# Head-wise sums of squares as two one-pass products of high and low parts, behind the next chunk's key products

**Profiler page.** How to read it: one execution, slowest core, us unless ns; L and a number is a source line. 1 busy time by engine, 2 the same in 40 slices (tenths; PEclk the granted TensorE clock), 3 DMA queues, 4 the chain that set the end, 5 groups by cost and what they waited for, 6 DMA issues and landing times.

```text
span 114.2 us, 2342 instructions
## 1 busy us (share of the span) xinstructions
PE 105.7 (93%) x811; PEld 79.9 (70%) x811; DVE 76.2 (67%) x271; ACT 62.5 (55%) x125; POOL 40.6 (36%) x74
## 2 busy tenths in 40 slices
PE   6989898999999999799999999999999999999930
PEld 6778487776667687564667766666669999998830
DVE  3998819898475959462675718496298475756892
ACT  4753678673284686949671126323367656555340
POOL 6475000005031343413059941535035563030551
PEclk9999999999999999999999999999999999999999
DMA  2974600001210000000000000000000000303014
GB/s 60 265 206 136 183 25 0 6 0 46 48 37 13 3 6 0 0 6 0 0 0 3 0 0 0 9 0 0 0 0 0 0 6 0 92 0 92 0 52 132
DMA packets 7514, 4.07 MB, mean 36 GB/s; under 512 B 1840, under 2 KB 7056, under 8 KB 7504
## 3 DMA queue, kind: packets, MB, share of 16 engines
q1 hardware_dynamic: 6752, 3.73, 11.9%
q10 hardware_dynamic: 752, 0.21, 0.9%
HBM read 2.49 MB, written 1.05 MB: 31 GB/s over the span
## 4 chain that ended last, share of the span: by engine, by line
PE 81%; DVE 6%; issue 5%; ACT 3%; DMA 3%; POOLq 1%; POOL 1%; DVEq 0%
PE banks L597 9%; PE banks L557 9%; PE banks L538 8%; PE banks L531 8%; PE banks L462 4%; PE banks L439 4%; PE banks L384 4%; PE banks L400 3%; PE banks L492 3%; PE banks L583 3%; PE banks L585 3%; PE banks L410 3%; PE banks L480 3%; PE banks L373 3%; DMA gk_in<-in_L_attn_Wgk_dram 3%
## 5 line engine op out<-in xcount | busy, mean ns | idle before, releaser
L838 ACT ACTIVATE hid<-banks,b_col,alpha 128x512 f32<-128x512 f32 x16 | 12.2, 777 | 7.6 <-PE banks L585 7.6
L557 PEld LDWEIGHTS banks<-w_down,act_T 128*128 128x128 f32 (+1 forms) x96 | 12.4, 191 | 5.6 <-issue 3.9
L1129 DVE TENSOR_TENSOR act_T<-banks,gate_s 128x512 f32<-128x512 f32 (+1 forms) x12 | 8.1, 686 | 11.8 <-PE banks L538 7.1
L294 POOL TENSOR_SCALAR_AFFINE_SELECT att<-att 128x256 f32<-128x256 f32 x16 | 6.0, 410 | 26.7 <-ACT att L765 26.7
L808 ACT ACTIVATE gate_s<-banks 128x512 f32<-128x512 f32 (+1 forms) x12 | 7.0, 593 | 12.5 <-PE banks L531 12.5
L597 PEld LDWEIGHTS banks<-bin2T,hid 128*128 128x128 f32 x96 | 12.4, 191 | 0.9
L557 PE MATMUL banks<-w_down,act_T 128*128 128x128 f32 (+1 forms) x96 | 12.6, 276 | 0.2 <-DVE act_T L1129 0.2
L597 PE MATMUL banks<-bin2T,hid 128*128 128x128 f32 x96 | 12.6, 275 | 0.0
L531 PE MATMUL banks<-nT,w_gu 128*128 128x512 f32 (+1 forms) x24 | 12.3, 593 | 0.0
L538 PE MATMUL banks<-nT,w_gu 128*128 128x512 f32 (+1 forms) x24 | 12.3, 592 | 0.0
L347 POOL TENSOR_TENSOR ln_rs<-ln_ve,minus_half 128x1 f32<-128x1 f32 (+1 forms) x7 | 5.3, 756 | 12.5 <-DVE ln_ve L1173 12.5
(11 more groups left out here) (133 smaller groups left out, 225.4 us busy)
## 6 DMA issues: line engine op xcount, KB each, us to landing
xs<-_attn_hidden_states_dram SPq DMA_DIRECT2D x8, 128.0 KB, 3.3
out_dram<-xh SPq DMA_DIRECT2D x3, 256.0 KB, 2.3
w_in<-in_L_ffn_w_dram SPq DMA_DIRECT2D x2, 256.0 KB, 3.4
k_up<-qk SPq DMA_DIRECT2D x12, 32.0 KB, 2.0
out_dram<-xh SPq DMA_DIRECT2D x3, 64.0 KB, 1.7
gu_in<-in_L_attn_W_gate_dram SPq DMA_DIRECT2D x1, 176.0 KB, 3.1
gu_in<-in_L_attn_W_up_dram SPq DMA_DIRECT2D x1, 176.0 KB, 3.0
w_down<-in_L_attn_W_down_dram SPq DMA_DIRECT2D x2, 64.0 KB, 2.4
```

Source lines behind the costliest of these rows:

```text
L557: ins = pe.matmul(down_ps[c % 2][:, cols(t)], act_T[0:IW[j], n % 3, cols(t)], w_down[0:IW[j], j, :], start=(j == 0 and t == 0), stop=(j == ...
L838: act.activation(hid[:, n % 4, :], hid_ps[n % 3], ACT.Gelu, bias=b1_col[:, j:j + 1], scale=alpha1[:, j:j + 1]).then_inc(S["hid_ok"], 1)
L1129: dve.tensor_tensor(act_T[0:IW[j], n % 3, :], up_ps[n % 2][0:IW[j], :], gate_s[0:IW[j], n % 2, :], ALU.mult).then_inc(S["act_ok"], 1)
```

**Timings so far.**

| what | value |
|---|---|
| time of the profiled execution | 115.92 us |
| its span in the trace | 114.2 us |
| TensorE matmuls busy | 105.7 us (93%) |
| VectorE busy | 76.2 us (67%) |
| ScalarE busy | 62.5 us (55%) |
| GpSimd busy | 40.6 us (36%) |
| TensorE's share of the chain that ended last | 81% |
| share of the sums of squares in that chain, 26 to 60 us | 9.6% |
| granted TensorE clock, mean | 0.999 |
| last chunk: end of the gate multiply, end of the sum of squares | 49.52 us, 51.25 us |
| hidden layer, one-pass products: starts of high, low, high, low | 85.14, 85.45, 85.69, 85.92 us |

**Reference program.**

```python
def _rms(x, w):
    return x * jax.lax.rsqrt(jnp.mean(x * x, axis=-1, keepdims=True) + EPS) * w

q, k, v = (h @ Wq, h @ Wk, h @ Wv)
glog = jax.nn.log_sigmoid(h @ Wgk1 @ Wgk2 + bgk2) / GATE_NORMALIZER
o = _gla_chunk(q, k, v, glog, NUM_HEADS)
g_out = (h @ Wg).reshape(o.shape)
o = _rms(o, gnorm_w) * (g_out * sigmoid(g_out))     # mean over the 32 values of one head
attn_out = o.reshape(x.shape[0], x.shape[1], -1) @ Wo
x2 = attn_out + x
```

**Change tried.** The squares (`o_sq`, float32) are split in two tiles of the one-pass float32 type: VectorE copies them with rounding to `sq_hi`, and GpSimd subtracts this from the squares to get `sq_lo`. TensorE multiplies both with a copy of the block matrix of ones in that type and adds them up in the same PSUM bank. VectorE's copy stands behind the gate multiply of the same chunk, GpSimd's subtraction behind the chunk's masks (and behind `scale_x2` from the third chunk on). TensorE takes the sum of squares of chunk c behind the key-value products of chunk c+1, and that of the last chunk where it was.

```diff
+        same_ones = sb("same_ones", [P, P], F32R)
+        sq_hi = sb("sq_hi", [P, 2, CH], F32R)
+        sq_lo = sb("sq_lo", [P, 2, CH], F32R)
...
+            def low_squares(c):                                   # GpSimd
+                pool.wait_ge(S["sqhi_ok"], c + 1)
+                if c >= 2:
+                    pool.wait_ge(S["ssq_pe"], c - 1)
+                pool.tensor_tensor(sq_lo[:, c % 2, :], o_sq[:, c % 2, :], sq_hi[:, c % 2, :].bitcast(F32), ALU.subtract)\
+                    .then_inc(S["sqlo_ok"], 1)
+
             for c in range(NC):
                 mask(c, 0)
                 mask(c, 1)
                 if c >= 2:
                     scale_x2(c - 2)
+                low_squares(c)
...
             def sum_squares(c):                                   # TensorE
-                pe.wait_ge(S["osq_ok"], c + 1)
-                if c == 0:
+
+                pe.wait_ge(S["sqhi_ok"], c + 1)
+                if c == 0:
+                    pe.wait_ge(S["ones_ok"], 1)
                     pe.wait_ge(S["qk_ok"], NC)
                 if c >= 1:
                     pe.wait_ge(S["oln_ok"], c)
-                pe.matmul(ssq_ps, same_head[:, :], o_sq[:, c % 2, :], start=True, stop=True).then_inc(S["ssq_pe"], 1)
+                pe.matmul(ssq_ps, same_ones[:, :], sq_hi[:, c % 2, :], start=True, stop=False)
+                pe.wait_ge(S["sqlo_ok"], c + 1)
+                pe.matmul(ssq_ps, same_ones[:, :], sq_lo[:, c % 2, :], start=False, stop=True).then_inc(S["ssq_pe"], 1)
...
             for c in range(NC):
                 key_values(c)
+                if c >= 1:
+                    sum_squares(c - 1)
...
                     scores(c + 1)
                 else:
                     gate(0)
-                sum_squares(c)
+                    sum_squares(c)
...
             def square_o(c):                                      # ScalarE
                 act.wait_ge(S["o_pe"], c + 1)
                 if c >= 2:
-                    act.wait_ge(S["ssq_pe"], c - 1)
+                    act.wait_ge(S["sqlo_ok"], c - 1)
...
+            def high_squares(c):                                  # VectorE
+                if c >= 2:
+                    dve.wait_ge(S["ssq_pe"], c - 1)
+                dve.tensor_copy(sq_hi[:, c % 2, :], o_sq[:, c % 2, :]).then_inc(S["sqhi_ok"], 1)
...
             prepare_o()
+            dve.tensor_copy(same_ones[:, :], same_head[:, :]).then_inc(S["ones_ok"], 1)
             for c in range(NC):
                 mask(c, 0)
                 mask(c, 1)
...
                 gated(c)
+                high_squares(c)
                 if c >= 1:
                     residual(c - 1)
```

More of the change, by code:

```diff
@@ L193, in gla_block_and_binary_ffn @@
         S = {}
-        for name in ("eps_ok", "ident_ok", "consts_zero", "up_to_ok", "same_zero", "dsum_ok",
+        for name in ("eps_ok", "ident_ok", "consts_zero", "up_to_ok", "same_zero", "ones_ok", "dsum_ok",
                      "causal_ok", "att_zero", "keT_zero", "gk1T_ps", "gk1T_ok", "gkw_ps", "w_qk_ok", "w_v_ok", "w_z_ok",
@@ L200, in gla_block_and_binary_ffn @@
                      "v_ok", "v_act", "zb_ok", "zna_ok", "ze_ok", "zl_ok", "glog_ok", "dec_pe", "dec_ok", "qk_pe", "qk_ok", "k_ok",
-                     "kT_pe", "keT_ok", "s_pe", "attd_ok", "raw_ok", "attp_ok", "kv_pe", "carry_ok", "state_ok", "o_pe", "osq_ok", "ogs_ok", "ssq_pe",
+                     "kT_pe", "keT_ok", "s_pe", "attd_ok", "raw_ok", "attp_ok", "kv_pe", "carry_ok", "state_ok", "o_pe", "osq_ok", "sqhi_ok", "sqlo_ok", "ogs_ok", "ssq_pe",
                      "oln_ok", "ors_ok", "og_ok", "wo_pe", "x2_ok", "x2sqd_ok", "x2sqa_ok", "x2ln_ok", "x2ve_ok", "x2rs_ok", "x2rs3_ok", "n_ok",
```

**Forecast.** The loop was taken to be bound by GpSimd's mask releasing the output products, with TensorE full behind the last chunk. Terms summed to plus 1.8 us, taken as 1.4 on 116.98: 118.4 us, range 116.6 to 120.1.

**After the run.** The edit cost 2.1% of the run time.

The changed kernel took 118.5 us (median of 11 runs, 118.15 to 120.25) where the kernel before took 116.48 us in the same comparison. The ratio is 1.0213, with a 95% interval of 1.0164 to 1.0262: slower, by 2.0 us, and the interval lies on both sides of 2%.

A forecast was written before the change was run, and what follows sets the result against it.

The forecast's parts named there:

- A product that fills a wait buys nothing when it gets cheaper: Chunk loop: GpSimd's mask releases the output products, so a sum of squares some 0.4 us cheaper buys nothing.
- First chunk, plus 1.1 us: VectorE's copy to 32.95, GpSimd's subtraction to 34.25, where the mask began at 33.16 before: plus 1.1 us.
- Second and third chunk, plus 0.2 us each: Copy to 37.9, subtraction to 39.2 against the mask's 39.03 before: plus 0.2 us in each chunk.
- Last chunk, plus 0.35 us: Subtraction ends at 51.3, second product about 51.6 against 51.25, nothing else ahead of it in TensorE's order: plus 0.35 us.
- Some may be absorbed by small gaps: Sum of the chunk terms, plus 1.8 us, taken as 1.4 us because small gaps may absorb some.

**Why the prediction was right, and which of its steps were not.**

The prediction was plus 1.4 us on 116.98, to 118.4 us; measured were plus 2.0 us, from 116.48 to 118.5 us (ratio 1.0213, 1.0164 to 1.0262, so whether it is more than 2% stays open). The direction and the main cause held. That the two times lie only 0.1 us apart is luck: the base, a median of two executions (116.04 and 117.93 us), was 0.5 us too high, and the increase 0.6 us too small. The main cause is GpSimd's subtraction, which makes the low part (squares minus rounded squares): it stands in GpSimd's fixed order ahead of the next chunk's masks, and the masks release TensorE. With the low part taken away, and the later place and VectorE's copies kept, the kernel took 116.42 us, a ratio of 1.0006 (0.9987 to 1.0026) to before, and the second chunk's output products (those of the masked scores with the values) came 6.73 us behind the first's. With the subtraction alone put back, and TensorE not waiting for its result, they came 7.69 us behind, just as in the change. That kernel took 120.13 us; a lower TensorE clock (mean 0.975 in its trace) has a part in this.

In what follows, the filled kernel is the whole change with four products of zeros in TensorE's first gap; its trace shows the loop at the full clock.

**A product that fills a wait buys nothing when it gets cheaper: held for the second and third chunk, not for the rest.** TensorE looked full (93%), but in these chunks the output products were released by GpSimd's mask. The kernel with a single one-pass product per chunk, the cheapest here, was no faster than before (116.42 us), and its output products came there 6.73 and 5.86 us apart, before 6.73 and 5.87 us. But its next two steps, to the fourth chunk's output products and to the transposes behind the last sum, were 0.60 us shorter together, which the products behind them lost again; why was not settled, and the cheap product was never run in the old place. Another thing was missed: the later place is paid for by the cheap product. With the float32 product in the later place, the two shorter runs took 117.07 and 117.63 us, since the root and the norm start later and the output projection waits for them; output products came 6.21 us apart instead of 5.87 us.

**First chunk, plus 1.1 us: held, 0.97 us.** VectorE's copy took 0.42 us (0.47 predicted), the subtraction 1.28 us (1.25 predicted), and the mask began at 34.55 us where ScalarE's copy of the scores would have allowed about 33.6. Leaving only the first chunk unsplit (one float32 product, no copy, no subtraction) brought the kernel to 117.5 us (ratio 1.0109) and the second chunk's output products back to 6.73 us behind the first's, as before.

**Second and third chunk, plus 0.2 us each: the size was about right (0.30 and 0.23 us), the mechanism was not.** Predicted was a mask of GpSimd that starts late behind the subtraction. In the filled kernel's trace GpSimd's mask of the third chunk starts 0.66 us behind ScalarE's copy of the scores, as before. Of the 0.30 us, 0.18 were lost ahead of the scores, where the output projection had to wait for the late norm (it starts 1.99 us behind the output products instead of 1.89, and the scores 1.28 us behind it instead of 1.20). The other 0.12 us were lost at the masks: the first half of GpSimd's took 0.90 us instead of 0.77 and ended at 41.25 us, that of VectorE's, which began late, at 41.28, and the output products started at 41.35. In the fourth chunk it was VectorE's mask alone: its first half ended at 47.66 us, GpSimd's at 47.27, and the output products started at 47.71. VectorE was late because its square of `x2` took 0.87 us beside the subtraction instead of 0.29 us.

The Trainium skill, "SBUF — State Buffer", section "Who interferes with whom", says that a VectorE instruction with two inputs in SBUF contends with a GpSimd instruction that reads SBUF, for ports that one of them holds exclusively. The trace agrees: ahead of the third chunk's masks in the changed kernel the subtraction runs from 40.29 to 41.56 us, the square begins at 40.84, 0.55 us behind its start, takes 0.87 us and ends 0.15 us behind its end; the next square takes 0.28 us. In the kernel whose TensorE does not wait for the low part a square began 0.69 us behind the subtraction's start, took 0.73 us and again ended 0.15 us behind its end, as a square held until about the end of the subtraction would.

**Last chunk, plus 0.35 us: too small, 0.61 us.** The subtraction did stand alone ahead of TensorE's last low product. Of the error, 0.16 us is that the end of the old product was read as 51.25 us, a modelled end, where the next transposes had begun at 51.09 us. With only the last chunk unsplit, 0.52 us of the 0.61 came back in the trace; the rest was not isolated.

**No term for the ones: 0.13 us.** The copy of the block of ones (0.22 us) delays VectorE's first masks. The output products of the first chunk were 0.18 us later in the filled kernel's trace, 0.06 us of which was a later start of the whole; in the changed kernel's own trace they were 0.43 us later, 0.30 us of which was a later arrival of `x` by DMA.

**"Some may be absorbed by small gaps": nothing was.** The predicted terms added up to 1.8 us, and 0.4 us of that was struck off for absorption, with no gap named. In the filled kernel's trace the steps sum to 2.29 us, and the span grew by 2.3 us. The struck-off part is most of the difference between 1.4 and 2.0 us.

**The clock was not foreseen, and it is not the cause of the median.** In the profiled run of the change TensorE fell to 1.2 GHz from about 35.4 to 38.8 us, after a stretch of 2.4 us in which it had been busy 1.29 us. With four products of zeros in that gap it stayed at 2.4 GHz, and that profiled run was 1.28 us shorter. But the kernel with only the last chunk unsplit has the same gap, empty (busy 1.26 of the 2.4 us), and ran at 1.00 through that stretch in its profile, so it is not shown that the filling kept the clock. By their mean clock, three runs of the change had the slow stretch (119.36 to 119.80 us at 0.984 or 0.985) and six had not (118.15 to 118.5 us at 0.990 or more): it adds about 1 us to some runs, and what decides in which was not settled.

**What to carry to other kernels.**

Ahead of moving work to an engine with low mean load, read what that engine does next and who waits for it: GpSimd was 36% busy, but in the loop its mask was the instruction that released the output products, so the 1.28 us put ahead of it were on the path (0.97 us lost in the second chunk) unless a gap happened to lie there, as in the third. Making an operation cheaper helps only where the engine's next instruction isn't waiting for another engine. Moving it later can cost as much as its saving, if others wait for its result. When a trace shows several small delays at a saturated stage, add them up; a discount for "absorption" needs a gap that can be named.

**What the runs showed of the hardware.**

- VectorE's 128x128 multiply-reduce with both inputs in SBUF took 0.87 us beside a GpSimd subtraction of SBUF tiles, 0.28 to 0.29 us without one. The norm product (128x512, both inputs in SBUF) took 0.94 us beside GpSimd's masks instead of 0.69 us, and the four selects of these masks 1.93 us together instead of 1.49 us.
- A gap in which TensorE was busy 1.29 of 2.4 us was followed by 1.2 GHz for some 3 us in one trace, and a like gap (1.26 of 2.4 us) by no fall in another with the same work.
